# Attention kernel: value products of two steps in one burst, three buffers of transposed probabilities, loops written out

**Profiler page.** The page is one execution under the profiler, slowest core; times in us unless marked ns, Lnnn a source line. Parts: engine busy times, 40 slices in busy tenths (PEclk is TensorE's granted clock), DMA queues, the critical chain, the costliest instruction groups (busy, mean ns, idle before and its releaser), DMA issues.

```text
span 753.3 us, 16315 instructions
## 1 busy us (share of the span) xinstructions
PE 669.1 (89%) x5634; PEld 512.0 (68%) x5634; DVE 563.1 (75%) x1056; ACT 544.2 (72%) x826; POOL 249.3 (33%) x372
## 2 busy tenths in 40 slices
PE   0599607999999999999899999899999983999998
PEld 0266305777777777777777777677777762798887
DVE  4767506898988888888698989688898957546542
ACT  3665415989898999998789999699999981524432
POOL 4765400550361262073046036105400023213231
PEclk9999967999999999999999999999999997999999
DMA  8259998106004201400500510330000162010210
GB/s 282 99 177 238 251 267 289 25 9 168 10 1 139 45 2 64 121 2 9 169 9 9 151 26 1 112 66 8 9 2 8 46 220 92 1 56 29 84 57 29
DMA packets 39071, 63.67 MB, mean 85 GB/s; under 512 B 2116, under 2 KB 27480, under 8 KB 36952
## 3 DMA queue, kind: packets, MB, share of 16 engines
q1 hardware_dynamic: 39000, 62.67, 28.9%
HBM read 47.98 MB, written 14.68 MB: 83 GB/s over the span
## 4 chain that ended last, share of the span: by engine, by line
PE 78%; issue 5%; DMA 4%; SPq 4%; ACT 4%; DVE 3%; POOL 2%; POOLq 0%; DVEq 0%; ACTq 0%
PE score L1179 16%; PE pv L1206 16%; PE trB L1194 11%; PE trC L1194 11%; PE trA L1194 9%; PE score L1298 2%; DMA qst<-parts_scr 2%; PE score L1148 2%; SPq L395 2%; DMA parts_scr<-mask 2%; PE trA L1220 1%; PE pv L1339 1%; PE trA L1339 1%; ACT prob L734 1%; PE trA L1341 1%
## 5 line engine op out<-in xcount | busy, mean ns | idle before, releaser
L962 DVE CUSTOM_DVE_ANT_0 prob<-score,mask 128x1024 f32<-128x1024 f32 x256 | 302.5, 1218 | 44.8 <-PE score L1179 44.8
L734 ACT ACTIVATE prob<-prob,minrow 128x2048 f32<-128x2048 f32 x128 | 256.1, 2001 | 25.7 <-POOL minrow L602 23.3
L1179 PE MATMUL score<-kst,qst 128*128 128x512 f32 x512 | 185.5, 444 | 26.5 <-DMA qst<-parts_scr 19.1
L602 POOL TENSOR_SCALAR minrow<-minhalf 128x1 f32<-128x1 f32 x128 | 37.2, 291 | 358.0 <-DVE minhalf L962 343.6
L1206 PE MATMUL pv<-probT,vals 128*32 128x256 f32 x2048 | 123.8, 382 | 0.1
L581 POOL TENSOR_SCALAR mask<-mask 128x256 f32<-128x256 int32 x112 | 120.9, 1079 | 8.9
L1194 PE MATMUL trB<-ident,prob 128*128 128x128 f32 x704 | 108.6, 277 | 1.4 <-ACT prob L734 1.2
L1194 PE MATMUL trC<-ident,prob 128*128 128x128 f32 x704 | 108.3, 277 | 0.2 <-ACT probT L744 0.2
L1194 PEld LDWEIGHTS trB<-ident,prob 128*128 128x128 f32 x704 | 82.8, 141 | 28.1 <-ACT probT L744 6.3
L1194 PE MATMUL trA<-ident,prob 128*128 128x128 f32 x640 | 98.4, 277 | 1.5 <-ACT prob L734 1.4
L1179 PEld LDWEIGHTS score<-kst,qst 128*128 128x128 f32 x512 | 79.4, 196 | 29.4 <-issue 27.1
(11 more groups left out here) (132 smaller groups left out, 825.8 us busy)
## 6 DMA issues: line engine op xcount, KB each, us to landing
mask<-in_adj SPq DMA_DIRECT2D x8, 2048.0 KB, 9.9
parts_scr<-mask SPq DMA_DIRECT2D x16, 512.0 KB, 10.9
kst<-parts_scr SPq DMA_DIRECT2D x16, 512.0 KB, 14.9
qst<-parts_scr SPq DMA_DIRECT2D x32, 256.0 KB, 10.4
prob<-in_L_gnn_h_target SPq DMA_DIRECT2D x4, 512.0 KB, 4.6
prob<-in_x SPq DMA_DIRECT2D x4, 512.0 KB, 5.7
ht_scr<-prob SPq DMA_DIRECT2D x4, 512.0 KB, 12.0
ctx_scr<-csum SPq DMA_DIRECT2D x16, 128.0 KB, 1.9
```

The source lines that it names most:

```text
L602: pool.tensor_scalar(minrow[:, t % (MR // 2):t % (MR // 2) + 1], minhalf[:, 2 * t % MR:2 * t % MR + 1], minhalf[:, (2 * t + 1) % MR:(2 * t ...
L734: act.activation(a, a, ACT.Exp, bias=minrow[:, t % (MR // 2):t % (MR // 2) + 1], scale=-1.0, accum_out=denrow[:, p % 2, c, h:h + 1]).then_ ...
L962: dve.tensor_tensor_reduce(out=prob[:, (t + PR // 2) % PR, half * CH:(half + 1) * CH], in0=score[n % 2][:], in1=mask[:, p % 2, c, half * C ...
L1179: mm = pe.matmul(score[n % 2][:, k * GT:(k + 1) * GT], qst[:, p % 2, h, c * P:(c + 1) * P], kst[:, h, at:at + GT], start=True, stop=True)
```

**Timings so far.**

| what | value |
|---|---|
| time, median of 3 | 755.05 us (754.2 to 755.2) |
| profiled execution | 755.13 us, span 753.3 us |
| mean granted TensorE clock | 0.965 |
| PE busy | 669.1 us (89%) |
| DVE busy | 563.1 us (75%) |
| ACT busy | 544.2 us (72%) |
| POOL busy | 249.3 us (33%) |
| value products, pv L1206 | 123.8 us, 2048 matmuls |

**Task.**

```python
logits = jnp.einsum('thd,shd->hts', q, k)              # 8 x 2048 x 2048
logits = jnp.where(edge_mask[None] != 0, logits, NEG)
probs = jax.nn.softmax(logits, axis=-1)
ctx = jnp.einsum('hts,shd->thd', probs, v).reshape(T, D)
...
ht = ht + ctx @ Wo + bo
ff = jax.nn.gelu(layer_norm(ht) @ W1) @ W2
```

**Patch.** The value products of steps w-3 and w-2 are made together in every odd step w, into the two halves of the `pv` bank, and ACT copies both halves to `cpart` in one instruction. `probT` has three buffers instead of two, and the waits for a free buffer go back one step further. `sum_parts` comes one step later and stands ahead of the burst. On PE, ACT and DVE all four trips are written out, and no loop is left there (GpSimd keeps its own). A scratch area for descriptors is given as 1024 bytes.

```diff
-SUM_LAG = PV_LAG + HG
+SUM_LAG = PV_LAG + HG + 1
+TR = 3
-        probT = sb("probT", [P, 2, NB, PAIR])
+        probT = sb("probT", [P, TR, NB, PAIR])
...
-            return FULLS * u + j + 1 + (u - 1 - (1 if j < 4 else 0)) // HG
+            return FULLS * u + j + 1 + (u - 2 - (1 if j < 4 else 0)) // HG
...
 # ACT
-                    wait(act, s_pv, i * BU + u - 1)
+                    wait(act, s_pv, i * BU + u - 2)
-                    probT[:, u % 2, b:b + 4, c * P:(c + 1) * P],
+                    probT[:, (i * BU + u) % TR, b:b + 4, c * P:(c + 1) * P],
...
-                wait(act, s_pv, i * BU + u + 1)
+                wait(act, s_pv, i * BU + u + 2)
-                act.activation(cpart[:, u % CR, :], pv[:, 0:PAIR], ACT.Copy).then_inc(s_ctx, 1)
+                act.activation(cpart[:, u % CR:u % CR + 2, :], pv[:].rearrange("p (r t) -> p r t", r=2),
+                               ACT.Copy).then_inc(s_ctx, 2)
...
-                if due(PV_LAG):
-                    copy_context(i, w - PV_LAG)
+                if due(PV_LAG + 1) and w % 2 == 1:
+                    copy_context(i, w - PV_LAG - 1)
...
-            for w in range(BU):
-                step(0, w, True, False)
-            with act.Fori(1, TRIPS) as i:
+            for i in range(TRIPS):
                 for w in range(BU):
-                    step(i, w, False, False)
+                    step(i, w, i == 0, False)
...
 # DVE: the same for its waits on s_pv, its probT buffer and its loop
 # PE
-                wait(pe, s_ctx, i * BU + u)
+                if u % 2 == 0:
+                    wait(pe, s_ctx, i * BU + u)
...
-                        mm = pe.matmul(pv[HD * j:HD * (j + 1), 0:PAIR], vals[:, sblk, h * HD:(h + 1) * HD],
-                                       probT[:, u % 2, sblk, :], start=(k == 0), stop=(k == NB // HG - 1))
+                        mm = pe.matmul(pv[HD * j:HD * (j + 1), u % 2 * PAIR:(u % 2 + 1) * PAIR], vals[:, sblk, h * HD:(h + 1) * HD],
+                                       probT[:, (i * BU + u) % TR, sblk, :], start=(k == 0), stop=(k == NB // HG - 1))
...
-                if due(PV_LAG):
-                    context(i, w - PV_LAG)
                 if due(SUM_LAG) and (w - SUM_LAG) % HG == 0:
                     sum_parts(i, (w - SUM_LAG) // HG)
+                if due(PV_LAG + 1) and w % 2 == 1:
+                    context(i, w - PV_LAG - 1)
+                    context(i, w - PV_LAG)
...
-            for w in range(BU):
-                step(0, w, True, False)
-            with pe.Fori(1, TRIPS) as i:
+            for i in range(TRIPS):
                 for w in range(BU):
-                    step(i, w, False, False)
+                    step(i, w, i == 0, False)
...
-    nc = bacc.Bacc("TRN2", target_bir_lowering=False, num_devices=1)
+    nc = bacc.Bacc("TRN2", target_bir_lowering=False, num_devices=1, dynamic_dma_scratch_size=1024)
```

More of the change, by code:

```diff
@@ L158, in program @@
         htin = prob[:, 2, 0:GB * D].rearrange("p (b d) -> p b d", d=D)
-        cin_rest = probT[:, :, :, :].rearrange("p b s t -> p (b s t)")[:, 0:(NG - 1) * DC * GT].rearrange(
+        cin_rest = probT[:, 0:2, :, :].rearrange("p b s t -> p (b s t)")[:, 0:(NG - 1) * DC * GT].rearrange(
             "p (g c n) -> p g c n", g=NG - 1, c=DC)
@@ L785, in copy_rden @@
                 act.activation(rdT[:, g % 2, 0, :], bank[b][0:H, :], ACT.Copy).then_inc(s_rtc, 1)
-            for w in range(PV_LAG):
+            for w in range(PV_LAG + 1):
                 step(TRIPS, w, False, True)
@@ L936, in copy_full @@
                 if at == 0:
-                    wait(dve, s_pv, i * BU + u - 1)
+                    wait(dve, s_pv, i * BU + u - 2)
                 wait(dve, s_trD, (i * BU + u) * len(VECTOR_FULLS) + at + 1)
@@ L999, in step @@
                     denominators(i, w // H - 1)
-            for w in range(BU):
-                step(0, w, True, False)
-            with dve.Fori(1, TRIPS) as i:
+            for i in range(TRIPS):
                 for w in range(BU):
-                    step(i, w, False, False)
+                    step(i, w, i == 0, False)
             def rden_low(g):
@@ L1217, in sum_parts @@
                 else:
-                    wait_emptied(pe, i, at if isinstance(i, int) else sum_index(v + BU // HG))
+                    wait_emptied(pe, i, at if isinstance(i, int) and i == 0 else sum_index(v + BU // HG))
                 for j in range(HG):
```

**Outcome.** The edit cost 5.7% of the run time.

The changed kernel took 797.35 us (794.98 to 799.5, four runs), against 754.62 us for the kernel before (751.99 to 755.2): ratio 1.0573, 95% interval 1.0533 to 1.0612. It is slower by 43 us; 771 us was forecast.

A forecast was written before the change was run, and what follows sets the result against it. The prediction took TensorE as the narrow limit before, and a closed loop through the long burst and DVE as setting the pace after. It summed 755 + 26 - 10 = 771 us, 8 times in 10 within 752 to 786.

The forecast's parts named there:

- TensorE is the limit, but narrowly: Attention stage: the chain of waits runs through TensorE alone; in a 7.38 us step DVE has 1.0 us to spare.
- The written-out loops: Loop edges: writing the loops out removes two back edges, 6.8 us of idle TensorE, and slower rows: about -10 us.
- The third buffer of transposed probabilities: Attention stage: a third buffer of transposed probabilities was said not to loosen the closed loop; no size given.
- A closed loop: Two attention steps: DVE's copy frees a transpose bank; transposes and scores behind the burst feed DVE's minima; 15.35 us, before 14.76.
- the hand-over to ACT: Handing over to ACT's exponentials and back in the closed loop: adds some to 15.35 us, put at 15.6 us.
- DVE without idle: Part of the closed loop: behind the copy of first transposes, a whole DVE step without idle, 6.4 us.
- The sum: Whole kernel: 755 us before, 26 us added for the pairs, 10 us taken off for the loops: 771 us.
- The term for the pairs: Attention stage: +0.8 us for each of 32 pairs of steps, +26 us.
- The term for the loops: Loop edges: about -10 us from writing the loops out.
- the loop over DVE alone: The closed loop through burst, transposes, DVE's minima and copy, before ACT's hand-over is added: 15.35 us for two steps.

**Why the prediction was wrong.**

The main cause: with the value products of two steps in one burst, the step without a burst leaves TensorE nothing to do while DVE, GpSimd and ACT, which the long burst has held up, work through the minima, exponentials and copies that the next transposes need. TensorE waited for exponentials 34 times, 46.7 us in all, against 2 times and 2.6 us before. With one burst in each step again and all else of the change kept, the kernel took 747.6 us instead of 797.35.

- *TensorE is the limit, but narrowly; the change takes hardly any of its work away.* Right: its busy time was 669.1 us before and 671.0 after. "Narrowly" was the point: from the first transposes behind a burst to the end of the exponential were 6.9 us before (372.88 to 379.76) and TensorE had 5.6 us of transposes and scores, and a burst to do in it, 7.4 us together (to 380.25). Without the burst it has 5.6.

- *The written-out loops give about 10 us back and fetching the code costs nothing.* Right: alone, they brought 756.5 to 746.3 us.

- *The third buffer of transposed probabilities doesn't help.* Right as far as the runs go: with it and one burst a step the kernel took 747.6 us, against 746.3 us with the loops alone written out. The double burst can't do without it, as it reads two buffers while the third is being filled, so no run separates the two. The Trainium skill, "Perfetto Trace Analysis", section "Optimization Strategy", says that a gap which comes again and again on the engine that should be saturated can mean too few buffers. Here the gap of 1.39 us came with a buffer of transposed probabilities more, and with one burst in each step it was gone; whether more than three banks for the transposes would shorten it, no run here shows. The section's other advice, to interleave stretches in which different engines are the limit, is close to what one burst in each step does.

- *A closed loop through the long burst, the transposes behind it and DVE's minima sets two steps' time.* The direction was right: the measured loop begins just there. *It takes 15.35 us, 15.6 with the hand-over to ACT.* This step failed; a pair without the sum of parts takes 16.62 us. The loop was closed at the wrong place: over the copy of a step's first transposes, one whole DVE step without idle later, to the last transpose group ahead of the next burst. In the stretch from 308.38 to 325.00 us that group doesn't wait: its bank was free at 323.82, and it started at 324.47 in its order. The wait that ends last comes earlier, at the first transposes of the next step's probabilities (322.20): ACT empties their bank only behind an exponential that needs the fourth minimum behind the burst. From there TensorE, in order, has 2.80 us of work ahead of the next burst. By the trace: burst 3.56 us (308.38 to 311.94), from its end to those transposes 10.26 us (to 322.20), and the rest of TensorE's step 2.80 us (to 325.00): 16.62 us. "DVE without idle" was wrong as well: TensorE comes late out of its waits, so DVE waits 0.53 us for the next scores, and its step took 7.18 us (315.95 to 323.13) and not 6.4.

- *The sum.* The term for the pairs was 0.8 us x 32 = 26 us; it is 51 us (797.35 against 746.3 us with the loops alone written out), or 1.6 us a pair over all 32. Within the stage a pair takes 16.86 us (mean of thirty, each second one with the sum of parts) against 15.13 us with the loops alone written out (290.60 to 320.87 for two pairs). The term for the loops was right.

- The longest wait isn't the one that sets the pace. With 1024 matmuls more, 32 in each step without a burst, TensorE no longer waited for the exponential there, and the time was 799.9 us, the same within the intervals: the gap is idle time and no cost of the burst; and a wait of 0.16 us behind it, for the bank that ACT empties, ended as late as before (10.26 us behind the burst).

- Which engine comes last is a matter of tenths. With exponentials of half the length the kernel took 784.8 us in one run, 12.5 less only, and a pair 16.27 us: TensorE then waited for a bank that DVE had still to copy out, 7.6 us behind the burst as in the changed kernel. So the loop over DVE alone was priced 0.9 us short (15.35 us), and ACT added 0.35 us to it where 0.25 had been allowed. A faster ACT alone would not have saved this order.

**What to carry to other kernels.**

Where engines pass a chain of work round, work that depends on nothing recent is filler: count, for each step, what the busiest engine can do between giving work away and needing the answer, and keep the filler spread over the steps so that this sum stays above the others' latency. To price a regrouping, take each wait in the engine's order, add to its end all that this engine must still do, in order, before it comes round again, and go by the latest; it needn't be the longest wait. Gather filler into one burst only where the switch that is saved is worth more than the time it covered.

**What was not expected of the hardware.**

The waits of 1.39 us didn't lower TensorE's clock: the granted clock was 1.00 in the attention stage after (140 to 640 us, in stretches of 100 us), while before, the stretches with a loop edge of about 3 us in or just ahead of them showed 0.93 (360 to 380 us) and 0.91 (480 to 500 us), and the first two scores behind an edge took 1.22 us instead of 0.71.
